# First attention of a sixteen-batch transformer block: head outputs sent through DRAM to the projection, which runs a third of a batch later

## What was changed

The copied outputs of each unit of four heads (`oTb`) are stored to a DRAM tensor `kept_o`. From there one transfer gathers the 16 heads' outputs as `ocol`, already in the layout that the projection reads, and one gathers the sums as 128x64. VectorE inverts the sums once a batch (step 27), the SyncE queue stores them and reads them back spread over the 8 rows of each head, and GpSimd multiplies. The projection moves from step 23 of one batch to step 5 of the next, the addition to x behind it. The 16 back-transposes, the 4 transposes, the 4 pairs of VectorE operations and the copy to `ocol` are gone. The transposition of the normalised x moves from step 5 to step 29 of the batch before, v from step 17 to 21, and where no next batch exists, two matmuls of constants stand in the places 13, 21 and 29.

```diff
+INVERTED = 27
+    rec = mem.sb("rec", [P, HEADS * GROUP // P])
+    ocol, spread_rec = mem.sb("ocol", [P, GROUP]), mem.sb("spread_rec", [P, GROUP])
+    def kept_busy(m, n):
+        ahead = {13: 1, 21: 1, 29: 2}.get(n)
+        return ahead and m + ahead >= groups and STEPS * m + n - LAG < total
...
     def vector(v):
-        def divided(w):
-            b, u = divmod(w, UNITS)
-            ov = misc[:, :].rearrange("p (t j r) -> p t j r", t=TILES, j=4)
-            o = otok[b % 2][:, :].rearrange("p (t h d) -> p t h d", t=TILES, d=HDIM)
-            rc = rec[w % 2]
-            v.wait_ge(oTT, w + 1)
-            if u == 0 and b >= 2:
-                v.wait_ge(fT, b - 1)
-            m = st.at(v.reciprocal(rc[:, :, :], ov[:, :, :, HDIM]))
-            v.wait_ge(st.sem, m)
-            v.tensor_tensor(o[:, :, 4 * u:4 * u + 4, :], ov[:, :, :, 0:HDIM], rc[:, :, :].unsqueeze(3).to_broadcast([P, TILES, 4, HDIM]), ALU.mult).then_inc(on, 1)
+        def inverted_sums(b):
+            v.wait_ge(sums, 16 * (b + 1))
+            if b:
+                v.wait_ge(inverted, 16 * b)
+            v.reciprocal(rec[:, :], rec[:, :]).then_inc(inverse, 1)
...
-                if n == 8 and old:
-                    divided(UNITS * (m - 2) + 2)
-                if n == 16 and old:
-                    divided(UNITS * (m - 2) + 3)
-                if n == 20 and m + 2 < groups:
+                if n == INVERTED and old:
+                    inverted_sums(m - 2)
+                if n == 6 and m >= 3:
+                    ended(m - 3)
+                if n == 8 and m + 2 < groups:
                     stats(m + 2, 0, 2)
...
-                if n == 24 and old:
-                    ended(m - 2)
-                if n == 26 and now:
-                    divided(UNITS * (m - 1))
...
     def pool(p):
+        def divided(b):
+            p.wait_ge(came, 16 * (b + 1))
+            p.wait_ge(divisor, 16 * (b + 1))
+            p.tensor_tensor(ocol[:, :], ocol[:, :], spread_rec[:, :], ALU.mult).then_inc(on, 1)
...
     def sync(sp):
+        def outputs(w):
+            b, u = divmod(w, UNITS)
+            sp.wait_ge(oT, w + 1)
+            if u == 0 and b:
+                sp.wait_ge(came, 16 * b)
+                sp.wait_ge(sums, 16 * b)
+            sp.dma_start(kept_o[4 * u:4 * u + 4, :, :].rearrange("j r n -> (j r) n"), oTb[w % 2][:, :]).then_inc(kept[w % 2], 16)
+        def gather(b):
+            for written in kept:
+                sp.wait_ge(written, 16 * UNITS // 2 * (b + 1))
+            sp.dma_start(rec[:, :], kept_o[:, HDIM, :].rearrange("h (c n) -> h c n", c=P // HEADS)).then_inc(sums, 16)
+            if b:
+                sp.wait_ge(fp, b)
+            sp.dma_start(ocol[:, :], kept_o[:, 0:HDIM, :]).then_inc(came, 16)
+        def invert(b):
+            sp.wait_ge(inverse, b + 1)
+            if b:
+                sp.wait_ge(divisor, 16 * b)
+            sp.dma_start(kept_rec.rearrange("h (c n) -> (h c) n", c=P // HEADS), rec[:, :]).then_inc(inverted, 16)
+            sp.wait_ge(inverted, 16 * (b + 1))
+            sp.dma_start(spread_rec[:, :], kept_rec.unsqueeze(1).to_broadcast([HEADS, HDIM, GROUP])).then_inc(divisor, 16)
...
     def scalar(a):
         def out(w):
             a.wait_ge(w_, 2 * TILES * (w + 1))
             if w >= 2:
-                a.wait_ge(oTT, w - 1)
+                a.wait_ge(kept[w % 2], 16 * (w // 2))
             a.activation(oTb[w % 2][:, :], obank[:, :], ACT.Copy).then_inc(oT, 1)
-        def final(b):
-            a.wait_ge(fT, b + 1)
-            if b:
-                a.wait_ge(fp, b)
-            a.activation(ocol[:, :], misc[:, :], ACT.Copy).then_inc(fc, 1)
...
     def tensor(pe):
-        def out(w):
-            pe.wait_ge(oT, w + 1)
-            misc_free(pe, "out", w)
-            turn_back(pe, misc, oTb[w % 2], ident).then_inc(oTT, 1)
-        def final(b):
-            pe.wait_ge(on, UNITS * (b + 1))
-            misc_free(pe, "final", b)
-            turn(pe, misc, group(otok[b % 2][:, :]), ident).then_inc(fT, 1)
+        def constant(k):
+            misc_free(pe, "constant", k)
+            for _ in range(2):
+                pe.matmul(misc[:, :], K["spread"][:, 0, :], K["spread"][:, 0:4, :].rearrange("p c n -> p (c n)"), start=True, stop=True)
...
-                if n == 5 and new:
-                    turned(m + 1)
-                if n == 7 and old:
-                    out(UNITS * (m - 2) + 2)
+                if n == 5 and m >= 3:
+                    projected(m - 3)
...
-                if n == 15 and old:
-                    out(UNITS * (m - 2) + 3)
-                if n == 17 and new:
+                if n == 21 and new:
                     project_v(m + 1)
-                if n == 21 and old:
-                    final(m - 2)
-                if n == 23 and old:
-                    projected(m - 2)
-                if n == 25 and now:
-                    out(UNITS * (m - 1))
-                if n == 30 and now:
-                    out(UNITS * (m - 1) + 1)
+                if n == 29 and m + 2 < groups:
+                    turned(m + 2)
+                if kept_busy(m, n):
+                    constant(STEPS * m + n)
```

More of the change, by code:

```diff
@@ L599, in attn0 @@
     total = STEPS * groups
-    (var, root, normed, biased, xT, xc, qp, kp, qr, kr, ql, kl, vp, vx, s_, mx, mt, mT, mr, t_, p_, w_, oT, oTT, on,
-     fT, fc, fp, done) = signals(nc, ctx, name, "var root normed biased xT xc qp kp qr kr ql kl vp vx s mx mt mT mr t p w oT oTT"
-                                 " on fT fc fp done")
+    (var, root, normed, biased, xT, xc, qp, kp, qr, kr, ql, kl, vp, vx, s_, mx, mt, mT, mr, t_, p_, w_, oT, on,
+     fp, done) = signals(nc, ctx, name, "var root normed biased xT xc qp kp qr kr ql kl vp vx s mx mt mT mr t p w oT on fp done")
+    kept = signals(nc, ctx, name, "kept0 kept1")
+    came, sums, inverse, inverted, divisor = signals(nc, ctx, name, "came sums inverse inverted divisor")
     dq, dk, dm = [signals(nc, ctx, name, f"{n}0 {n}1 {n}2") for n in ("dq", "dk", "dm")]
@@ L616, in attn0 @@
     oTb = mem.ring("oT", 2, [P, GROUP])
-    rec = mem.ring("rec", 2, [P, TILES, 4])
-    otok = mem.ring("otok", 2, [P, GROUP])
-    ocol = mem.sb("ocol", [P, GROUP])
+    rec = mem.sb("rec", [P, HEADS * GROUP // P])
+    ocol, spread_rec = mem.sb("ocol", [P, GROUP]), mem.sb("spread_rec", [P, GROUP])
     sbanks, tbanks = [mem.ps(f"s{i}") for i in range(3)], [mem.ps(f"t{i}") for i in range(3)]
@@ L624, in attn0 @@
     spread_m = nc.dram_tensor(name + "_spread_m", [4, BLOCK, GROUP], F32, kind="Internal").ap()
+    kept_o = nc.dram_tensor(name + "_kept_o", [HEADS, BLOCK, GROUP], F32, kind="Internal").ap()
+    kept_rec = nc.dram_tensor(name + "_kept_rec", [HEADS, GROUP], F32, kind="Internal").ap()
     xg = lambda b: X[:, b, :, :]
@@ L634, in uses_of_misc @@
         for m in range(groups + 3):
[L635 to L654, removed]
+            for n in range(STEPS):
+                if n == 2 and 1 <= m <= groups:
+                    yield "maxima", m - 1
+                if n == 5 and m == 0 and groups > 1:
+                    yield "x", 1
+                if n == 5 and m >= 3:
+                    yield "proj", m - 3
+                if n == 9 and m + 1 < groups:
+                    yield "q", m + 1
+                if n == 13 and m + 1 < groups:
+                    yield "k", m + 1
+                if n == 21 and m + 1 < groups:
+                    yield "v", m + 1
+                if n == 29 and m + 2 < groups:
+                    yield "x", m + 2
+                if kept_busy(m, n):
+                    yield "constant", STEPS * m + n
     misc_uses = list(uses_of_misc())
@@ L672, in misc_free @@
                 pe.wait_ge(mr, k + 1)
[L673 to L676, removed]
             if kind == "proj":
@@ L740, in vector @@
                     moments(1)
-        for m in range(groups + 2):
-            old, now = m >= 2, 1 <= m <= groups
+        for m in range(groups + 3):
+            old, now = 2 <= m < groups + 2, 1 <= m <= groups
             for n in range(STEPS):
@@ L747, in vector @@
                     maxima(m - 1)
-                if n == 8 and old:
-                    divided(UNITS * (m - 2) + 2)
-                if n == 16 and old:
-                    divided(UNITS * (m - 2) + 3)
-                if n == 20 and m + 2 < groups:
+                if n == INVERTED and old:
[3 more added lines that the diff above has]
+                if n == 8 and m + 2 < groups:
                     stats(m + 2, 0, 2)
-                if n == 22 and m + 2 < groups:
+                if n == 10 and m + 2 < groups:
                     stats(m + 2, 2, TILES)
-                if n == 24 and old:
-                    ended(m - 2)
-                if n == 26 and now:
-                    divided(UNITS * (m - 1))
-                if n == 29 and m + 2 < groups:
+                if n == 12 and m + 2 < groups:
                     moments(m + 2)
-                if n == 31 and now:
```

(86 more changed lines are left out.)

## What the kernel has to compute

```python
def _L0_attn_ref(x, qkv_w, qkv_b, proj_w, proj_b):
    H = 16
    D = C // H
    b, n, c = x.shape
    scale = (c // H) ** (-0.5)
    qkv = x @ qkv_w + qkv_b
    qkv = qkv.reshape(b, n, 3, H, D)
    q, k, v = jnp.moveaxis(qkv, 2, 0)
    attn = jnp.einsum('bnhd,bmhd->bhnm', q, k) * scale
    attn = jax.nn.softmax(attn, axis=-1)
    out = jnp.einsum('bhnm,bmhd->bnhd', attn, v).reshape(b, n, c)
    out = out @ proj_w + proj_b
    return out

x = x + 0.5 * _L0_ffn_ref(...)
x = x + _L0_attn_ref(_layernorm(x, axis=-1), ...)
x = x + 0.5 * _L0_ffn_ref(...)
...
```

## Where the time went without the edit

| | before |
|---|---|
| median of 3 runs | 3262.22 us (3254.28 to 3267.88) |
| profiled execution, its own time | 3287.01 us |
| its span | 3285.2 us |
| mean granted TensorE clock | 0.905 |
| TensorE matmul busy | 2902.0 us (88%) |
| VectorE busy | 2549.6 us (78%) |
| ScalarE busy | 1791.8 us (55%) |
| GpSimd busy | 919.2 us (28%) |
| first and last score matmul of the attention | 433.0 and 1210.7 us |

### Profiler output for the unedited kernel

The page is one execution under the profiler, slowest core; times in us unless marked ns, Lnnn a source line. Parts: engine busy times, 40 slices in busy tenths (PEclk is TensorE's granted clock), DMA queues, the critical chain, the costliest instruction groups (busy, mean ns, idle before and its releaser), DMA issues. The chain is left out here.

```text
span 3285.2 us, 47363 instructions
## 1 busy us (share of the span) xinstructions
PE 2902.0 (88%) x15778; PEld 1773.0 (54%) x15778; DVE 2549.6 (78%) x6662; ACT 1791.8 (55%) x3223; POOL 919.2 (28%) x885
## 2 busy tenths in 40 slices
PE   6999879999999998999976698899899999989753
PEld 4666534444444443666644565566566656556432
DVE  7998768989989871899967898776476687697765
ACT  3544307778877774445445455464345555655444
POOL 2212121211211101122101555565233323434233
PEclk9999958999999996999985789899899999999965
DMA  4434322222212201344420000000000000000000
GB/s 130 101 83 104 81 98 95 76 77 95 86 67 95 83 25 52 79 104 94 89 52 1 1 14 20 13 26 20 33 10 11 14 14 7 14 7 26 7 7 26
DMA packets 71611, 167.26 MB, mean 51 GB/s; under 512 B 8792, under 2 KB 9416, under 8 KB 67144
## 3 DMA queue, kind: packets, MB, share of 16 engines
q1 hardware_dynamic: 69192, 160.04, 17.0%
q10 hardware_dynamic: 2176, 4.19, 0.3%
HBM read 120.68 MB, written 43.52 MB: 50 GB/s over the span
## 5 line engine op out<-in xcount | busy, mean ns | idle before, releaser
L697 DVE TENSOR_REDUCE att_mx<-att_s 128x1 f32<-128x512 f32 x1024 | 636.9, 683 | 92.6 <-PE att_s L949 91.7
L874 ACT ACTIVATE att_pt<-att_t 128x512 f32<-128x512 f32 x1024 | 548.5, 603 | 183.7 <-PE att_t L959 181.4
L949 PE MATMUL att_s<-att_k,att_q 32*128 32x512 f32 x1024 | 333.1, 532 | 31.2 <-DVE att_mx L697 16.0
L970 PE MATMUL att_o<-att_pt,att_vx 128*32 128x256 f32 x4096 | 335.8, 414 | 10.5 <-ACT att_oT L880 9.6
L959 PE MATMUL att_t<-att_q,att_k 32*128 32x512 f32 x1024 | 321.1, 521 | 2.9 <-ACT att_pt L874 2.6
L959 PEld LDWEIGHTS att_t<-att_q,att_k 32*128 32x128 f32 x1024 | 135.2, 190 | 217.5 <-ACT att_pt L874 106.5
L949 PEld LDWEIGHTS att_s<-att_k,att_q 32*128 32x128 f32 x1024 | 143.6, 194 | 69.8 <-DVE att_mx L697 51.3
L460 ACT ACTIVATE ffnA_h<-ffnA_up,b 128x512 f32<-128x512 f32 x144 | 98.6, 686 | 131.5 <-PE ffnA_up L105 131.0
L460 ACT ACTIVATE ffnB_h<-ffnB_up,b 128x512 f32<-128x512 f32 x144 | 98.6, 686 | 130.5 <-PE ffnB_up L105 130.0
L970 PEld LDWEIGHTS att_o<-att_pt,att_vx 128*32 128x32 f32 x4096 | 92.1, 112 | 143.4 <-ACT att_pt L874 70.3
L1896 ACT ACTIVATE att1k_sq<-att1k_k 128x512 f32<-128x512 f32 x128 | 76.1, 595 | 167.1 <-PE att1k_k L105 167.0
(11 more groups left out here) (535 smaller groups left out, 7710.7 us busy)
## 6 DMA issues: line engine op xcount, KB each, us to landing
ffnA_weights<-ffnA_weights SPq DMA_DIRECT2D x128, 256.0 KB, 5.3
att_q<-att_spread_q SPq DMA_DIRECT2D x16, 1024.0 KB, 5.0
att_k<-att_spread_k SPq DMA_DIRECT2D x16, 1024.0 KB, 4.8
att_spread_q<-att_qhi SPq DMA_DIRECT2D x32, 256.0 KB, 2.5
att_spread_k<-att_khi SPq DMA_DIRECT2D x32, 256.0 KB, 4.0
twk_hi<-ffnB_weights SPq DMA_DIRECT2D x32, 256.0 KB, 4.0
twk_lo<-ffnB_weights SPq DMA_DIRECT2D x32, 256.0 KB, 5.2
tgk_hi<-ffnB_weights SPq DMA_DIRECT2D x32, 256.0 KB, 6.1
```

Source lines behind the costliest of these rows:

```text
L697: v.tensor_reduce(top[b % 2][:, t, h + n % 2:h + n % 2 + 1], sbanks[n % 3][:, :], AX, ALU.max, negate=True).then_inc(mx, 1)
L874: a.activation(pt[k % 8][:, n % 2, :], tbanks[n % 3][:, :], ACT.Exp, scale=scale).then_inc(p_, 1)
L949: pe.matmul(sbanks[n % 3][:, :], qb[b % 3][r, u, t * P:(t + 1) * P], kb[b % 3][r, u, :], start=True, stop=True).then_inc(s_, 1)
L970: last = pe.matmul(obank[j * BLOCK:(j + 1) * BLOCK, cols], vxb[b % 3][:, t, 4 * u + j, :], pt[(2 * g + j // 2) % 8][:, j % 2, cols], start ...
```

## Forecast, written ahead of the run

VectorE and TensorE were taken to bound the steady attention together. From 3262 us, 35 us saved over about 16 batches and 7 us added at the end gave 3234 us, range 3205 to 3266.

## On the chip

Run time went down by 1.3%.

| | before | after |
|---|---|---|
| median | 3262.11 us (3254.28 to 3267.88, 4 runs) | 3219.88 us (3214.16 to 3220.84, 4 runs) |
| ratio | | 0.9868, 95% interval 0.9845 to 0.9892 |
| profiled execution, its own time | 3287.01 us | 3214.16 us |
| its mean granted TensorE clock | 0.905 | 0.917 |

The kernel is 42 us (1.3%) faster, clear of the interval but less than 2%. The two profiled executions differ by 73 us, because the one of before lies 25 us above its own median. The difference in half-clock time that the two profiles show may therefore be larger than in a typical execution.

A forecast was written before the change was run, and what follows sets the result against it.

The forecast's parts named there:

- Both engines bind together, 2.2 us a batch: Steady attention: VectorE and TensorE bound it together; both get shorter, saving 2.2 us a batch, 35 us over about 16 batches.
- The batch of 48.9 us: Steady attention before the change: 393 maxima in 300 us make 6.14 batches, so a batch lasts 48.9 us.
- VectorE's net saving: Steady attention: 2.2 us a batch of multiplications and reciprocals leave VectorE, a wider reciprocal adds 0.3, so 1.9 are saved.
- The transfers have many steps of slack in the steady part: Steady attention: the added transfers have many steps of slack, since the projection waits until step 5 of the next batch.
- Four transfers in series at the end cost 7 us: Last batch's chain: four serial transfers of at least 2.0 us each and a GpSimd multiplication add some 7 us net.
- The constants' matmuls are few, I count nothing: Attention's tail: these matmuls may lift the clock, partly at 0.50, but are few, so nothing was counted for them.
- The clock falls in the steady part: Steady attention: TensorE without full-array transposes gets 0.50 in parts; two tenths give near 3290 us; chance of any slower end 0.14.

## Afterwards

### Why the prediction was right in its direction and short in its size

**The cause.** The kernel became 42 us faster (3262.11 to 3219.88 us, ratio 0.9868, 0.9845 to 0.9892), mainly because each of the attention's batches (512 tokens) lasts 45.5 us instead of 47.7 at full clock: the transposes (16 back-transposes and 4 more a batch) and the four reciprocal-and-multiply pairs have left TensorE and VectorE, which feed each other through three PSUM banks. The proof is in putting them back into the changed kernel:

| put back into the changed kernel | batch | time |
|---|---|---|
| nothing | 45.5 us | 3219.88 us |
| 3.2 us of transposes on TensorE | 47.1 us | 3248.34 us |
| 2.2 us of pairs on VectorE, reading PSUM | 47.5 us | 3251.20 us |
| both | 48.6 us | 3269.17 us |

The added times, 28, 31 and 49 us, are 15 batches times 1.6, 2.0 and 3.1 us, with 3.6 us more in the tail (what follows the last score matmul) where the transposes are back (24 + 3.6, 30, and 46.5 + 3.7): the two accounts agree within 2 us. Part of that closeness is luck. The last three times are of later sessions, in which the kernel before had 3268.20 and 3267.41 us; by the ratios to it the added times are 24, 27 and 44 us, 3 to 6 us less than the batches give. The batch lengths are read in the traces and do not depend on this.

**"Both engines bind together, 2.2 us a batch".** Right, and the number too, 47.7 to 45.5 us. 15 such batches are 33 us, where I had written 35. The batch of 48.9 us that I had counted from the maxima was not the full-clock one: two batches in or partly in that stretch had been lengthened to 51.5 us. VectorE's 44.6 us a batch were worked out with it; at full clock they are 43.5. How the gain comes about was read less well. I took VectorE's net saving as 1.9 us (2.2 of pairs less 0.3 for the wider reciprocal). The reciprocal takes 0.54 us. And with the statistics of the next batch moved to steps 8 to 12, the small `att_rstd` operation now runs against GpSimd and takes 0.90 us instead of 0.17, which the diff did not make me ask about. The two small operations on the maxima became shorter in exchange, 0.60 to 0.49 us together in the batches at full clock. The timeline of the changed kernel shows the collision:

```profile
822.24 1.28 POOL L761 TENSOR_TENSOR att_qlo<-att_qraw,att_qhi 128x512 fp32r<-128x512 f32 x1
822.24 0.37 DVE L689 BATCH_NORM_AGGREGATE att_mv<-att_stats 128x2 f32<-128x6 f32 x4
822.64 0.90 DVE L691 TENSOR_SCALAR att_rstd<-att_mv 128x4 f32<-128x4 f32 x1
```

GpSimd's operation ends at 823.52 and `att_rstd` at 823.54. So the change put 0.54 + 0.73 - 0.11 = 1.16 us a batch back on VectorE. With both kinds of work put back the batch took 48.6 us, and 48.6 - 1.16 is 47.4, within 0.3 us of the batch of the kernel before. So the moved work and its by-products account for the 2.2 us within 0.3, if the 1.16 us count in full. What the other order of uses of the shared PSUM bank did was not measured by itself; this last step is a sum, not a run of its own.

**"The transfers have many steps of slack in the steady part".** Right: up to the fourteenth batch GpSimd's product, the last link of the chain, ended 5.4 to 7.6 us before TensorE began to project it, four to five steps of 1.4 us; the projection stands 14 of the 32 steps later than before.

**"Four transfers in series at the end cost 7 us".** Right: from the last copy out of PSUM to the last addition it is 14.3 us instead of 6.25, 8.0 us more.

**"The constants' matmuls are few, I count nothing".** This is the term that missed. Seven pairs of matmuls of constants, whose results nobody reads, stand in places of the last batches that have no next batch to prepare. They kept the granted clock at 1.00 (2.4 GHz) behind the last scores, up to the last copy out of PSUM. With these matmuls alone left out, the clock from the last scores to the last copy out of PSUM was 0.67 and the stretch 73.3 us; with them it was 1.00 and 56.2 us. The traces give them 17 us, the medians 13.6 (3233.46 against 3219.88 us), the ratios to the kernel before, each timed in its own session, 11. The row that should have warned me was in the profile before: behind the last scores ScalarE was busy only 5.17 of 10 us with the clock at 0.50 and TensorE busy all 10, so the tail was bound by a slow TensorE and a full clock was worth a good deal. A smaller item was missing too: even without the constants, that stretch was 7.6 us shorter than before (80.9 to 73.3). Some 3.6 of them are the transposes, by the runs that put them back at a clock of 1.00, or 5.4 at the 0.66 of the kernel before (an estimate, 3.6 / 0.66); the rest was not taken apart. With both items the sum is 3262 - 33 + 8 - 14 - 8 = 3215 us, against 3219.88 measured; the medians of the kernel before alone differed by 6 us between two sessions (3262.11 and 3268.20). The forecast of 3234 us was near 3219.88 without this part of the mechanism.

**"The clock falls in the steady part" as the way to end slower.** The fear was that TensorE, without its transposes, would be granted 0.50 there. It went the other way. In the profiled run of the kernel before the clock stood at 0.50 for 37.5 us between 513 us and the last scores, in five spells, and the batches hit by four of them took 50.2 to 53.9 us instead of 47.7; the changed kernel had none there. About 18 us of the difference between the two profiled runs are mainly due to that. It is not the same in each run: over 23 timed runs of the kernel before, the mean clock went from 0.918 at 3253.74 us to 0.907 at 3280.43 us. The changed kernel's four runs lie within 7 us.

Why the kernel before has these spells is settled only in part. In its trace three of the 16 subtractions that close a batch's maxima began within 0.01 us of GpSimd's addition of a bias to X and took 1.35 us instead of 0.27. Each time TensorE then sat idle for 1.35 to 1.36 us (neither a matmul nor a weight load), and two of the three times the clock fell within 0.1 us of the moment when it resumed, at 728.1 and 970.4 us:

```profile
726.20 1.28 POOL L786 TENSOR_TENSOR X<-X,apb 128x512 f32<-128x512 f32 x1
726.21 1.35 DVE L709 TENSOR_TENSOR att_mt<-att_mx,att_mt 128x64 fp32r<-128x64 f32 x1
...
728.22 0.79 PE L949 MATMUL att_s<-att_k,att_q 32*128 32x512 f32 x1 [1.36 <-DVE att_mx L697]
```

In the changed kernel no such subtraction took over 0.28 us before the last scores, and TensorE's longest idle time between 530 and 1150 us was 0.61 us. The other three spells of the kernel before have no idle time over 0.3 us in the 4 us ahead of them. The edited kernels agree in part. With VectorE's pairs put back so that they read SBUF, the multiplications stalled behind GpSimd for up to 1.4 us; thirteen spells came, 61.4 us of them, and eleven of these began within 4 us of the start of an idle time of TensorE of 0.6 us or more, but nine other such idle times had no spell behind them. With these pairs and the transposes back there were three spells, 17.1 us, each behind an idle time of 0.63 to 0.68 us. The transposes alone gave one, 6.8 us, behind one of 0.98 us. The pairs from PSUM alone, with 0.57 us at most, gave none. With these pairs and the transposes there were two, 10.2 us, though no idle time exceeded 0.41 us. So long single idle times often came ahead of a spell, but they were neither needed nor enough, and no run isolates them.

### What to carry to other kernels

When two engines feed each other through a few buffers, work on either lengthens the loop: 3.2 us more of TensorE work cost 1.6 us a batch, 2.2 us of VectorE work 2.0, and both together 3.1, less than the sum of the two, so price them together. In a tail where TensorE is busy throughout at half clock, ask first what would hold the clock; 14 matmuls whose results nobody reads gave 11 to 17 us here. And when a diff moves small operations to other steps, look up what the neighbouring engine does at the new step: here one operation went from 0.17 to 0.90 us. A mean over a long stretch can hide such collisions, so read the batches with and without them apart.

### What the runs showed of the hardware

Some small VectorE operations from SBUF to SBUF that start while GpSimd is inside an elementwise operation end only with it. In the changed kernel all 13 executions of `att_rstd` (128x4) that began so ended 0.02 to 0.03 us behind GpSimd's and took 0.60 to 0.90 us instead of 0.17. A 128x128 multiplication of two SBUF inputs took 1.14 to 1.40 us in all 20 such cases of the attention, and 0.29 in the other 44. Not every operation does so: the 128x16 reciprocal from SBUF took 0.24 us in 12 executions that began inside a GpSimd operation, as it did elsewhere. The same multiplication with one input in PSUM took 0.29 us (at most 0.293) in all of its 57 executions, 24 of which began inside a GpSimd operation. The Trainium skill, in "SBUF — State Buffer", section "SBUF: two separate sides", calls the port pair that VectorE and GpSimd share an exclusive lock, held for a whole instruction, which a VectorE operation with two SBUF inputs needs as well, against a GpSimd operation that reads SBUF. The stretched multiplication, with two SBUF inputs, agrees: it ended 0.15 us behind the GpSimd operation that had begun 0.29 us ahead of it. Its section "Who interferes with whom" counts `tensor_scalar`, the form of `att_rstd`, among those that can take the pair, under conditions on its operands; the trace agrees with 0.90 us against 0.17.

A few matmuls held the granted clock here. The 14 matmuls of 128x128 by 512 columns, of which six ran behind the last scores, made the difference between a mean granted clock of 0.67 and one of 1.00 in the stretch up to the last copy out of PSUM. The other eight ran between 1118.3 us and the last scores.
